# Causal attention on one core: the mask of the diagonal score squares as one product over 128 rows per head instead of two products over 64 rows

**Trace summary.** How to read it: one execution, slowest core, us unless ns; L and a number is a source line. 1 busy time by engine, 2 the same in 40 slices (tenths; PEclk the granted TensorE clock), 3 DMA queues, 4 the chain that set the end, 5 groups by cost and what they waited for, 6 DMA issues and landing times. The chain is left out here.

```text
span 2578.5 us, 36902 instructions
## 1 busy us (share of the span) xinstructions
PE 2088.7 (81%) x13147; PEld 1561.9 (61%) x13162; DVE 1819.8 (71%) x3159; ACT 1168.1 (45%) x2323; POOL 587.1 (23%) x674
## 2 busy tenths in 40 slices
PE   4799925553889579946489999999782999999997
PEld 2599814443555369945355555555371888888886
DVE  5577769887677658759778888888165566666664
ACT  2465526441755244515327777777574222222221
POOL 3555500000643024423433333332110000000000
PEclk9899967776899889979869999999796999999998
DMA  3000010000000110003411111110044000000001
GB/s 129 9 1 1 1 52 1 0 1 17 9 18 22 43 54 23 1 31 133 148 27 42 42 42 42 43 40 21 12 148 170 18 17 17 17 17 17 17 1 65
DMA packets 105481, 97.39 MB, mean 38 GB/s; under 512 B 8416, under 2 KB 92128, under 8 KB 104800
## 3 DMA queue, kind: packets, MB, share of 16 engines
q1 hardware_dynamic: 104320, 92.67, 11.6%
q10 hardware_dynamic: 992, 2.49, 0.3%
HBM read 57.00 MB, written 38.01 MB: 37 GB/s over the span
## 5 line engine op out<-in xcount | busy, mean ns | idle before, releaser
L2245 DVE TENSOR_REDUCE attention_negmax<-attention_psum_a 128x2 f32<-128x1024 f32 (+3 forms) x384 | 355.1, 953 | 72.4 <-PE attention_psum_a L2151 42.0
L2281 ACT ACTIVATE attention_weights<-attention_psum_b 128x512 f32<-128x512 f32 (+3 forms) x768 | 322.9, 498 | 130.4 <-PE attention_psum_b L2177 127.4
L2764 ACT ACTIVATE moe_hf<-moe_psum_hidden 128x512 f32<-128x512 f32 x176 | 105.3, 598 | 330.8 <-PE moe_psum_hidden L114 330.8
L2177 PE MATMUL attention_psum_b<-attention_qT,attention_kT 64*128 64x512 f32 (+3 forms) x768 | 211.6, 418 | 5.4 <-ACT attention_weights L2281 2.4
L2145 PE MATMUL attention_psum_a<-attention_kT,attention_qT 64*128 64x512 f32 (+3 forms) x768 | 177.8, 406 | 11.0 <-DVE attention_negmax L2245 7.0
L2177 PEld LDWEIGHTS attention_psum_b<-attention_qT,attention_kT 64*128 64x128 f32 x768 | 104.7, 189 | 120.4 <-ACT attention_weights L2281 90.0
L2090 POOL TENSOR_SCALAR_AFFINE_SELECT attention_weights<-attention_weights 128x512 f32<-128x512 f32 x128 | 81.5, 637 | 387.3 <-ACT attention_weights L2281 387.3
L2191 PE MATMUL attention_psum_pv<-attention_weights,attention_v_in 128*32 128x512 f32 (+3 forms) x1536 | 166.4, 514 | 1.0 <-POOL attention_weights L2090 0.9
L2145 PEld LDWEIGHTS attention_psum_a<-attention_kT,attention_qT 64*128 64x128 f32 x768 | 91.2, 191 | 57.8 <-DVE attention_negmax L2245 17.6
L1096 PE MATMUL bitnet_psum_bank<-bitnet_xh,W1Q 128*128 128x512 f32 x128 | 53.5, 506 | 43.7 <-DVE bitnet_cv L1260 42.8
L2151 PE MATMUL attention_psum_a<-attention_mask_halves,attention_eye_halves 64*128 64x128 bf16 x1024 | 87.2, 227 | 0.0
(11 more groups left out here) (451 smaller groups left out, 6454.8 us busy)
## 6 DMA issues: line engine op xcount, KB each, us to landing
qkv<-qkv_out SPq DMA_DIRECT2D x32, 512.0 KB, 2.9
attention_qk_in<-qkv SPq DMA_DIRECT2D x16, 512.0 KB, 4.2
attention_v_in<-qkv SPq DMA_DIRECT2D x16, 512.0 KB, 4.4
xf_turned<-after_xs SPq DMA_DIRECT2D x32, 256.0 KB, 2.0
moe_xs<-xf_turned SPq DMA_DIRECT2D x8, 1024.0 KB, 6.3
X<-in_x SPq DMA_DIRECT2D x4, 1024.0 KB, 12.1
residual<-cross_l_out SPq DMA_DIRECT2D x32, 128.0 KB, 1.7
mlp_r<-residual SPq DMA_DIRECT2D x32, 128.0 KB, 2.0
```

Source lines behind the costliest of these rows:

```text
L2177: pe.matmul(bank[:, 0:cols.stop - cols.start], kT[q, k, h // 2, j * P:(j + 1) * P], qT[q, k, h // 2, cols], start=True, stop=True).then_in ...
L2245: v.tensor_reduce(nm[:, f, i, 2 * p:2 * p + 2], ring_a[x % 2][:, :, 0:n_cols], AX.X, ALU.max, negate=True)\
L2281: act.activation(pt[:, x % PT, h, lo:HALF], ring_b[(k + y) % 3][:, 0:HALF - lo], ACT.Exp).then_inc(b_read.sem, 1)
L2764: act.activation(hf[:, j % 2], hid[u % RING][:], ACT.Gelu).then_inc(act_read.sem, 1)
```

**Old kernel.**

| what | value |
|---|---|
| time, median of 3 runs (lowest, highest) | 2578.31 us (2572.82, 2586.81) |
| the profiled execution's own time / its span | 2581.24 us / 2578.5 us |
| mean granted TensorE clock | 0.909 |
| TensorE (PE) busy, matmuls | 2088.7 us, 81%, x13147 |
| VectorE (DVE) busy | 1819.8 us, 71% |
| ScalarE (ACT) busy | 1168.1 us, 45% |
| mask products of pass one (L2151) | first start 1294.6 us, last 1819.7 us, x1024 |
| first transpose of attention (L2129) | starts at 1286.83 us, released by the DMA that fills the mask halves |
| keys of the first item stacked by GpSimd (L2070) | from 1284.66 us, 1.48 us long |

**Task.**

```python
h = _rms(x, n1_w)
heads = lambda w_: (h @ w_.T).reshape(B, T, HEADS, HD).transpose(0, 2, 1, 3)
q = _rms(heads(wq), qn_w)
k = _rms(heads(wk), kn_w)
v = heads(wv)
scores = jnp.einsum('bhqd,bhkd->bhqk', q, k) * HD ** (-0.5)
causal = jnp.tril(jnp.ones((T, T), bool))
scores = jnp.where(causal[None, None], scores, -jnp.inf)
attn = jax.nn.softmax(scores, axis=-1)
ao = jnp.einsum('bhqk,bhkd->bhqd', attn, v).transpose(0, 2, 1, 3).reshape(B, T, C) @ wo.T
```

**Patch.** In each diagonal unit of pass one, the mask was added to each of two heads' squares by two bf16 products of 64 rows (an identity half times a mask half); it is now added by one bf16 product of 128 rows for each head. The two small tensors with the halves, the eight small DMAs that filled them and TensorE's wait for those DMAs go; TensorE waits for GpSimd's mask itself.

```diff
-        eye2, mask2 = (sb(w, [P, 2, P], BF16) for w in ("eye_halves", "mask_halves"))
...
-        halves_in, square_free = sem("halves_written"), sem("square_free")
+        square_free = sem("square_free")
...
-                sp.wait_ge(prepared, 2)
-                for to, of in ((eye2, G["EYEB"]), (mask2, mask_a)):
-                    for s in range(2):
-                        for e in range(2):
-                            part = slice((e ^ s) * KEYS, ((e ^ s) + 1) * KEYS)
-                            sp.dma_start(to[e * KEYS:(e + 1) * KEYS, s, :], of[part, :]).then_inc(halves_in, 16)
...
-                pe.wait_ge(halves_in, 128)
+                pe.wait_ge(prepared, 2)
...
                     if diag:
-                        for s in range(2):
-                            for e in range(2):
-                                q = slice(e * KEYS, (e + 1) * KEYS)
-                                m = pe.matmul(bank[:, e, n_cols - P:n_cols], eye2[q, s, :], mask2[q, s, :],
-                                              start=False, stop=s == 1)
+                        for e in range(2):
+                            m = pe.matmul(bank[:, e, n_cols - P:n_cols], G["EYEB"][:], mask_a[:], start=False, stop=True)
```

**Predicted.** TensorE's order was taken to bind most in attention. 38 us more on TensorE, perhaps 40% hidden, left 23 us; less under 1 us for DMAs, +22 us gave 2600 us, range 2576 to 2625 us.

**After the run.** The kernel now needs 1.0% more time.

| what | before | after |
|---|---|---|
| time, median (lowest, highest) | 2575.57 us (2570.67, 2586.81), 4 runs | 2607.05 us (2602.53, 2608.81), 4 runs |
| span of the profiled execution | 2578.5 us | 2605.7 us |
| mean granted TensorE clock | 0.909 | 0.91 |
| matmuls in the records (the change removes 512; a few records are missing) | 13147 | 12650 |

The kernel became slower: ratio 1.0102, 95% interval 1.0079 to 1.0124, which is about 26 us. The span grew by 27.2 us.

The account below looks back on a forecast made before the run.

Parts of the forecast that it names:

- What binds: Middle of attention: TensorE's order binds most, records covering 98.91 of 100 us; VectorE (82.66) binds in stretches, hiding a part.
- Little work is removed: Diagonal units' mask: four half-height products take 0.09 us to the next product, two full-height ones about 0.11 us.
- Two changes of shape a unit: Around the mask of a diagonal unit: tile shape changes ahead of and behind it, 0.09 us each.
- Where it is not paid: Diagonal units with a transpose or a product with the values behind the mask: less than the full 0.20 us.
- The upper bound: Diagonal unit on TensorE: at most 0.09 + 0.09 + 0.02 = 0.20 us more.
- The assumed mean of 0.15 us: TensorE's added time per diagonal unit; for 256 units, 38 us more.
- What reaches the end: Attention: VectorE and ScalarE hide perhaps 40% of TensorE's 38 us, leaving 23 us.
- The removed DMAs: At the start, ahead of the first transposes: dropping the mask-half DMAs gives back under 1 us.
- The strongest way to the other side: Mask behind scores: full-height load slips in, no shape change paid, VectorE waits 0.03 us less a unit; 2570 us.

**Why the prediction was right.**

**The main cause.** The full-height mask products stand between half-height products, and TensorE pays about 0.09 us each time the shape of its tile changes. With two mask products of 128 rows instead of four of 64 the kernel took 2607.05 us for 2575.57 us (ratio 1.0102), and all of it lies in attention, 553.20 for 526.20 us. With the four half-height products kept and only one full-height product of a single column of zeros put in front of them, it lost more, ratio 1.0203; the same single column at half height cost 1.0021. So neither the streaming nor one instruction more makes the loss; the change of shape does. A single column in a tile of 128 rows by 32 columns cost 1.0202, so it is not the width of the weight load either.

None of these kernels separates the change of shape from something else that a full-height product does: it stands behind both row halves of TensorE, which run independently of each other before. The traces do separate them on the way out. Behind the last full-height mask product a half-height product starts after 0.149 us, a product with the values (128 rows by 32 columns) after 0.149 us too, and a transpose, which has the same shape, after 0.056 us. On the way in, where two scores of 512 columns start 0.003 us apart, the mask starts 0.094 us later than it did. What the row halves add is seen in some units. In one with scores of 128 columns the kernel before started the next unit's score 0.10 us behind the second head's score and the kernel after starts it 0.42 us behind: 0.32 us more, of which two changes of shape are 0.19 us. That the rest is the lost freedom of the halves is read from the timeline and was not tried by itself.

**What binds.** The prediction took TensorE's order as the binding one in attention, with VectorE hiding a part. TensorE's matmul records cover 99.44 of 100 us after, 98.91 us before, and the two other engines do the same work in more time. Right.

**Little work is removed.** The prediction held that four half-height products cost about as much as two full-height ones, because the two row halves run side by side: 0.09 us against 0.11 us. The starts agree: with half height the next product starts 0.10 us behind the first mask product (1565.73 to 1565.83 us). With full height the second mask product starts 0.066 us after the first; each further one, in the kernel with four of them, comes about 0.056 us later. So the two take some 0.12 us. The page's busy time, which fell from 87.2 to 75.1 us, would have pointed the wrong way.

**Two changes of shape a unit.** The size, 0.09 us each, was read from the rows of the kernel before and held: after a score of 512 columns the mask starts 0.44 us behind the scores instead of 0.34 us, and from the last full-height mask product to a half-height one it is 0.149 us where a full-height transpose follows after 0.056 us, which is 0.093 us more. The Trainium skill, page "TensorEngine Tiling (Array Packing)", section "Key Properties", states that changing the tiling mode, as opposed to the tile, drains TensorE. The trace agrees in that a change of shape costs those 0.09 us and a change of tile alone nothing: two score products of different row halves start 0.003 us apart.

**Where it is not paid.** The prediction allowed 0.20 us a unit at most and took off something for units with a transpose or a product with the values behind them. Taking off is right for the transposes (30% of the units): 0.390 us before and 0.393 us after from the second head's score to the transpose, because the kernel before already changed the shape there, behind the mask. It is right for the products with the values too (6%), 0.35 us before and 0.37 us after. The upper bound was too low: units with a half-height product behind them lost 0.218 us (0.246 us between the same two products in the program's order), for two changes of 0.093 us, about 0.03 us for mask products that no longer run side by side, and in some units what the row halves had gained by running out of step. The assumed mean of 0.15 us compares with 0.139 us (or 0.156 us), and 38 us with 35.6 us (or 40 us). That it came out close is partly luck: the 0.15 us was worked out from no row, and more than half of the units lost over 0.20 us while most of the others lost next to nothing.

**What reaches the end.** The prediction took VectorE and ScalarE to hide 40%, and this step failed: it was worked out from no row. Attention grew by 27.0 us, which is 24% less than 35.6 us. At full clock 0.111 us a unit arrived, which is 20% less than the 0.139 us, and 29% less than the 0.156 us. With it the forecast of 22 us came out under the measured 26 us. The share is no constant of the kernel: with one full-height column put in front of the half-height mask products 0.177 us of 0.195 us a unit arrived, and with the two full-height mask products made twice another 0.100 us of 0.108 us. Nor is it shown that what is missing was hidden by the other engines: the time in attention that no matmul record covers fell by 3.6 us alone, from 14.0 to 10.4 us. One difference between the kernels is when VectorE's input comes: with the single column the mask itself is made after the change of shape, while in the changed kernel the mask's last record ends only 0.045 us later in the mean (0.585 for 0.540 us behind the second score). Whether that makes the difference stays open.

**The removed DMAs.** Forecast: under 1 us. The first transposes of attention start 9.44 us after the stage's first load instead of 9.78 us, a gain of 0.34 us, since the stacking of the first keys ended just before the DMAs did. Right.

**The strongest way to the other side** was a full-height load slipping in behind the half-height scores so that no change is paid, for 2570 us. It does not: in the changed kernel the mask starts 0.427 us behind the second head's score of 512 columns instead of 0.333 us, and ahead of a transpose, behind a score of 256 columns, 0.209 us instead of 0.118 us (medians), so the change of shape is paid in front of it.

**What to carry to other kernels.**

Before two small products are merged into one that uses more rows of TensorE, look at the shape of what stands on either side: here a change of shape cost 0.09 us each way, more than one full-height mask product more (0.06 us), and 512 products fewer saved less than that. A product is free of that price on the side where its neighbour has the same shape, rows and columns both, so put it next to one such, or keep it in the shape of its neighbours. Compare distances between starts on TensorE, not busy time, which fell here while the kernel became slower.

**What the runs showed of the hardware that I had not expected.**

- The price of a change of shape did not depend on the new shape: from 64*128 to 128*128 and back, and from 64*128 to 128*32 and back, the two kernels took 2629.34 and 2629.98 us, and the column of zeros held up the mask behind it by 0.11 us in both. From 128*128 to 128*32, a change in columns alone, cost the same 0.093 us as from 128*128 to 64*128 (0.149 us to the next start in both, 0.056 us without a change).
- The two row halves do not keep in step: in a unit with scores of 128 columns a mask product started (1570.72 us in the kernel before) ahead of the second head's score (1570.77 us), and that room is gone where a full-height product stands behind both.
- A half-height product of one column and its load between neighbours of the same shape stood 0.04 us ahead of the next mask product (1561.48 and 1561.52 us) and cost 0.21% of the time over 256 units (0.03% to 0.39%), 5 us or 0.02 us each.
- Distances between products are reproduced to a few nanoseconds: 109 ns between transposes and 202 ns from a transpose to a half-height product, before and after.
